# FFN tail of an audio tower: second products and transposes in pairs of batches

### What does this kernel compute?

```python
h = _L0_tok_ref(x, W, b, gamma, beta)                  # five taps -> 746 x 128, relu, batch norm
h = h + _L0_attn_ref(_layernorm(h, axis=-1))           # 746 x 746 attention in each batch
n = _layernorm(h, axis=-1)
ll, lh, hl, hh = _haar_dwt2(n)                         # 2x2 Haar bands, 373 x 64
ll_up = _interp_linear_last(ll, 128)
g = gelu(einsum('bfc,hc->bfh', ll_up, fc1_w) + fc1_b)  # first product, 512 hidden
ll_new = einsum('bfh,oh->bfo', g, fc2_w) + fc2_b       # second product, 64 out
h = h + _haar_idwt2(ll_new, lh, hl, hh)
```

### Which lines change?

On TensorE, up to batch 5, `project` of an even batch and of the next odd one stand in a row, and so do their `transpose_change`, each between two calls of `hidden`. The transposes of batch 7's low band, with their wait, now stand ahead of `project(4, 0)` and `hidden(6)`. VectorE's list is put in the matching order. No operation is added or dropped.

```diff
--- before.py
+++ after.py
@@ -680,26 +680,26 @@
 
 
             project(0, 0)
+            project(1, 1)
             hidden(2)
-            project(1, 1)
             transpose_change(0, 0)
+            transpose_change(1, 1)
             hidden(3)
             project(2, 0)
-            transpose_change(1, 1)
+            project(3, 1)
             hidden(4)
-            project(3, 1)
             transpose_change(2, 0)
+            transpose_change(3, 1)
             hidden(5)
-            project(4, 0)
-            transpose_change(3, 1)
-            hidden(6)
             pe.wait_ge(change_ok, 4)
             transpose_ll(B - 1, ll_last_ps)
+            project(4, 0)
             project(5, 1)
+            hidden(6)
             transpose_change(4, 0)
-            project(6, 0)
             pe.wait_ge(ll_last_ok, 1)
             transpose_change(5, 1)
+            project(6, 0)
             hidden(7)
             transpose_change(6, 0)
             project(7, 1)
@@ -1214,24 +1214,24 @@
 
             add_attention(B - 1, 1)
             band_change(0, 0)
+            band_change(1, 1)
             second_moments(B - 1)
+            finish(0, 0)
             second_offsets(B - 1)
-            band_change(1, 1)
-            finish(0, 0)
+            finish(1, 1)
             band_change(2, 0)
-            finish(1, 1)
+            band_change(3, 1)
             band(B - 1)
             residual(B - 1)
-            band_change(3, 1)
             finish(2, 0)
-            band_change(4, 0)
             finish(3, 1)
             dve.wait_ge(ll_tr, B + 1)
             nc.vector.tensor_copy(ll_t[:, B - 1, :], ll_last_ps).then_inc(ll_last_ok, 1)
+            band_change(4, 0)
             band_change(5, 1)
             finish(4, 0)
+            finish(5, 1)
             band_change(6, 0)
-            finish(5, 1)
             finish(6, 0)
             band_change(7, 1)
             finish_last()
```

### What does the profiler show before the change?

The page is one execution under the profiler, slowest core; times in us unless marked ns, Lnnn a source line. Parts: engine busy times, 40 slices in busy tenths (PEclk is TensorE's granted clock), DMA queues, the critical chain, the costliest instruction groups (busy, mean ns, idle before and its releaser), DMA issues.

```text
span 203.7 us, 4063 instructions
## 1 busy us (share of the span) xinstructions
PE 195.0 (96%) x1354; PEld 160.3 (79%) x1354; DVE 130.1 (64%) x462; ACT 120.1 (59%) x216; POOL 42.6 (21%) x63
## 2 busy tenths in 40 slices
PE   7999999998899999799999999999999999999991
PEld 2999999994369969669869879779689699756651
DVE  1454444446726385998996797796846614569893
ACT  3453444325776673979389296394592798279530
POOL 2000000001322356263552622331110200020000
PEclk9999999999999999999999999999999999999997
DMA  5463530000000524404333134003006000004336
GB/s 145 102 171 60 117 78 14 0 0 2 2 3 0 101 53 75 84 2 80 77 72 62 24 77 79 0 0 77 2 3 77 0 2 3 0 0 150 124 124 207
DMA packets 34216, 11.46 MB, mean 56 GB/s; under 512 B 27128, under 2 KB 34136, under 8 KB 34200
## 3 DMA queue, kind: packets, MB, share of 16 engines
q1 hardware_dynamic: 33510, 10.61, 23.9%
q10 hardware_dynamic: 690, 0.65, 1.0%
HBM read 3.48 MB, written 3.06 MB: 32 GB/s over the span
## 4 chain that ended last, share of the span: by engine, by line
PE 71%; DVE 13%; POOL 5%; issue 3%; DMA 3%; ACT 3%; DVEq 1%; SPq 1%; POOLq 0%; ACTq 0%
PE bank L583 20%; PE bank L451 16%; PE bank L567 5%; PE bank L566 5%; PE bank L568 5%; PE bank L615 4%; PE bank L404 3%; PE bank L602 2%; PE bank L603 2%; DVE z L1054 2%; POOL h_halves L369 2%; PE bank L421 1%; DMA ht_halves<-h_halves 1%; DMA zt<-z_split 1%; PE bank L426 1%
## 5 line engine op out<-in xcount | busy, mean ns | idle before, releaser
L583 PE MATMUL bank<-z,e 128*128 128x129 f32 (+1 forms) x576 | 68.1, 276 | 0.0
L583 PEld LDWEIGHTS bank<-z,e 128*128 128x128 f32 (+1 forms) x576 | 66.7, 190 | 0.9
L790 ACT ACTIVATE e<-bank,shift_c 128x746 f32<-128x746 f32 x48 | 42.4, 882 | 28.7 <-PE bank L568 26.4
L566 PE MATMUL bank<-zt 128*128 128x373 f16 x94 | 30.3, 322 | 1.5 <-DMA zt<-z_split 1.4
L567 PE MATMUL bank<-zt 128*128 128x373 f16 x96 | 30.9, 322 | 0.1
L568 PE MATMUL bank<-zt 128*128 128x373 f16 x96 | 30.9, 322 | 0.0
L842 ACT ACTIVATE g<-bank,fc_bias 128x374 f32<-128x374 f32 x32 | 15.7, 574 | 10.9 <-PE bank L603 10.9
L740 ACT ACTIVATE y<-bank,bias_c 128x373 f32 (+1 forms) x16 | 9.1, 572 | 20.0 <-PE bank L451 20.0
L388 POOL TENSOR_TENSOR ln_rstd<-ln_var,minus_half 128x6 f32<-128x6 f32 x8 | 10.7, 1337 | 44.3 <-DVE ln_mean L1017 44.3
L918 DVE BATCH_NORM_STATS2 bn<-y (+1 forms) x16 | 8.8, 549 | 17.1 <-ACT y L740 17.1
L805 ACT ACTIVATE n<-h,ln_off,ln_rstd 128x128 f32<-128x128 f32 x48 | 19.3, 483 | 0.0
(11 more groups left out here) (144 smaller groups left out, 304.0 us busy)
## 6 DMA issues: line engine op xcount, KB each, us to landing
out<-r SPq DMA_DIRECT2D x7, 256.0 KB
xin<-in_x SPq DMA_DIRECT2D x8, 160.0 KB
out<-r SPq DMA_DIRECT2D x7, 117.0 KB
xin<-in_x SPq DMA_DIRECT2D x8, 74.4 KB
xin<-in_x SPq DMA_DIRECT2D x16, 32.0 KB
fc_rows<-in_L_ffn_fc_w SPq DMA_DIRECT2D x1, 256.0 KB, 3.2
out<-r ACTq DMA_DIRECT2D x1, 256.0 KB
xin<-in_x SPq DMA_DIRECT2D x8, 29.2 KB
```

Source lines behind the costliest of these rows:

```text
L566: nc.tensor.matmul(dst, w_hi_z, zt[:, par, 0, 0:NP], start=True, stop=False)
L583: last = nc.tensor.matmul(o_ps[:, par, j * (C + 1):(j + 1) * (C + 1)], e[0:rows, k, tile_cols(i):tile_cols(i) + P], z[zu][0:rows, k, :], s ...
L790: nc.scalar.activation(e[:, i, 0:T].rearrange("p (a n) -> p a n", a=2), s_bufs[i % 3 if b >= 2 else i % 2], ACT.Exp, bias=shift_c[:, :]).t ...
```

### What were the times without the change?

| what | value |
|---|---|
| time, median of 3 runs | 205.31 us (204.79 to 205.59) |
| the profiled execution's own time | 205.55 us |
| its span | 203.7 us |
| TensorE (PE) busy | 195.0 us, 96% |
| VectorE (DVE) busy | 130.1 us, 64% |
| ScalarE (ACT) busy | 120.1 us, 59% |
| chain that ended last, by engine | PE 71%, DVE 13%, POOL 5% |

### What was expected?

TensorE was taken to bound the kernel up to 193 us, then mostly VectorE's tail. Batch 7's change 2.1 us later, with some handoffs uncounted, gave 205.31 + 2.2 = 207.5 us, range 206.2 to 208.9 us.

### Faster or slower?

Change in run time: +1.3%.

The kernel became slower: 207.99 us (median of 6) against 205.05 us, a ratio of 1.0131 with a 95% interval of 1.0098 to 1.0165. The profiled one is of the second group (209.10 us), so its span is 3.5 us longer than before's, more than the medians differ.

What follows compares the result with a forecast made beforehand.

Steps and rivals of the forecast that it cites:

- TensorE is never idle before 193 us in the kernel before: Kernel before: TensorE never idle up to 193 us; from there the last chain runs mostly over VectorE's tail.
- TensorE stands about 2.0 us, up to 189.7 us: Behind hidden(5), done at 187.7 us, TensorE waits 2.0 us for batch 3's reduction, ending at about 189.7 us.
- reaches batch 7's change 2.1 us later than before: VectorE's tail: batch 7's change starts at 200.8 us instead of 198.67 us, 2.1 us more, some handoffs uncounted.
- Three pairs save three switches of 0.16 us: TensorE's second products: three pairs instead of six separate ones remove three switches of 0.16 us, at most 0.5 us.
- The other side: Batch 3's reduction ends by 187.7 us, TensorE never stands, three saved switches give 204.8 us; chance of faster 0.06.

### Why was the prediction right, and what it left out?

The forecast was 207.5 us in a range of 206.2 to 208.9 us; the median is 207.99 us, 1.3% slower than before. **The main cause is the place of one wait.** The transposes of batch 7's low band write the bank half that batch 3's turned change occupies, so they wait for batch 3's reduction on VectorE. The change put them ahead of batch 4's second product and batch 6's first product. TensorE then stood idle for 1.77 us, which it had spent before on that work. With the wait alone put back behind the two, the kernel took 205.51 us (ratio 1.0004, 0.999 to 1.0018). With the wait moved early in the kernel before, only with what that order forces, and nothing paired, it took 208.36 us (ratio 1.0161, 1.0124 to 1.0198). With the changed order kept and the transposes given a free bank instead, it took 205.24 us (ratio 0.9993, 0.9977 to 1.0009).

Point by point:

- *TensorE is never idle before 193 us in the kernel before.* True of the tail, from 175 us on, on which the forecast rests. Earlier it is idle at times, for 1.39 us up to 86.60 us behind a DMA, the same in both kernels (1.41 us after).
- *TensorE stands about 2.0 us, up to 189.7 us.* Measured 1.77 us, up to 189.48 us. The path to it was read rightly: the last normalisation on ScalarE from 182.38 us for 2.42 us, then band and residual on VectorE, then the finishes of batches 2 and 3; the reduction began at 188.87 us.
- *Behind the gap the chain hands over between the engines and reaches batch 7's change 2.1 us later than before.* Right only at full clock: with the gap filled by products whose result nobody reads, the distance from the first second product to batch 7's change was 25.32 us, against 23.49 us before: 1.83 us more. The 0.3 us that is missing is the earlier end of the reduction; from the low band's transposes to batch 7's change it took 10.99 us, and the forecast had 11.0. In time it is less: the executions took 206.47 to 206.78 us (median 206.58), 1.0 us above the 205.57 us of the kernel before. Between the two profiled executions the difference is the start of the tail, 0.75 us earlier in the filled kernel (see the last section); whether it is so for the medians isn't shown.
- *The forecast left out the clock.* In the profiled execution TensorE, idle for 1.8 us and about 1 us back at work, was granted 0.50 of its clock from about 190.5 to 194 us, the level of 1.2 GHz; the second products of batches 4 and 5 took 4.36 us instead of 2.66. That is 1.70 us, and with the 1.83 us it makes the 3.5 us by which the two profiled executions differ. It came in half of the executions, 209.08 to 209.10 us against 206.58 to 206.90 us. The forecast, at 207.5 us, lies between the groups and describes neither: it is 0.6 to 0.9 us too high for the one and 1.6 us too low for the other. The median lies there too, as the middle of three and three, so that its closeness to the forecast is luck; a fourth execution of six at the lower clock would have put it at 209.08 us, outside the range. With the gap filled, none of six executions was at 209 us. The Trainium skill, "TensorE: Matmul & The Clock Gate", section "What's actually happening", says that a hardware block sets how many clock pulses pass "based on how busy the PE has been recently". The traces agree, with a granted clock of 0.50 behind the gap and 1.00 with it filled.
- *Three pairs save three switches of 0.16 us.* The switch is worth that: a pair took 2.66 us, two single ones 2 x 1.41 us. None of it reached the end. With the pairs of batches 0 to 3 kept and the wait put back behind batch 6's first product, the distance from the first second product to batch 7's change was 23.67 us against 23.49 us before, and with all three pairs kept and the low band in a free bank 23.58 us, since the end hangs on VectorE. In both of these kernels its new order also makes it stand 0.64 us for the transposes of batch 6.
- *The other side, reduction done by 187.7 us and 204.8 us in all.* It did not come: the reduction began only at 188.87 us. What that sentence described was in effect built by transposing the low band into a free bank, 205.24 us: no wait, no loss, but no gain that can be measured.

### What carries over to other kernels?

When a group of instructions is reordered on an engine that runs its list in order, look first at the waits that are moved with it: here a wait cost nothing as long as enough independent work stood ahead of it, and 2.9 us of such work moved behind it (186.95 to 189.84 us in the kernel with the wait put back). If the order is wanted, ask what buffer makes the wait, since another bank took the whole loss away. Work saved on one engine gains nothing where another engine's list sets the end, as with the switches here. And a gap on TensorE can cost as much again in clock: 1.77 us idle, and in half of the executions 1.7 us more behind it. Products whose result nobody reads, put into the gap, took that second cost away.

### What did the runs show of the hardware?

Behind the gap of 1.77 us TensorE was granted the lower clock in the profiled execution, and not at once: the clock was 1.00 up to about 190.5 us, a microsecond after the work had begun again, and then 0.50 up to about 193.9 us, though TensorE was busy all that time. With a gap of 1.45 us, in the kernel without pairs, the times had the same two levels (207.03 and 207.50 us, 209.22 and 209.34 us). Its profile is of an execution that kept 1.00, but the mean granted clock of its two long executions is 0.992, as in the three long ones of the kernel after; every other execution whose mean clock is on record has 0.994 or more, whatever the kernel. Of the two kernels with the gap 5 of 10 executions were at 209 us, of the three experiments without it or with it filled 0 of 26, and of the kernel before 0 of 23.

Elsewhere an idle stretch of nearly that size did not bring the lower clock. In every one of the six traces TensorE stands 1.37 to 1.43 us for a DMA in the middle of the kernel, and the clock stays at 1.00. In the kernel after:

```profile
...
86.56 0.33 PE L566 MATMUL bank<-zt 128*128 128x373 f16 x1 [1.41 <-DMA zt<-z_split]
...
```

The stretch around it, in the columns of above:

```profile
...
85.00:90.00 5.00, 3.59 (x24) 2.17 (x23) 4.54 (x15) 3.84 (x6) 3.49 (x4) 1.00 0.20 39
...
```

What decides between the two levels was not tested.

The other spread is at the start. In before's profiled execution the first three transposes took 0.85 us:

```profile
...
5.01 0.85 PE L410 MATMUL bank<-ident,wpad 128*128 128x128 f32 x3
...
```

In the profiled execution of the kernel with the gap filled they took 0.49 us:

```profile
...
4.80 0.49 PE L410 MATMUL bank<-ident,wpad 128*128 128x128 f32 x3
...
```

The instructions are the same, and the granted clock reads 1.00 in both. The first product behind them (L451) starts at 7.32 us in the one and at 6.56 us in the other, and the kernel behind it keeps that shift of about 0.75 us (first second product at 175.18 and at 174.43 us). The cause is open. Executions of the kernel before spread over 204.79 to 206.12 us. So a difference of 0.7 us between two traces of different kernels has to be looked for at the start before it is read as an effect of the change.
